# Layer norm's scaling on ScalarE one step later, and a new order of VectorE's work in a fused graph-network kernel

### What is the reference?

```python
# x: (16, 512, 128), adj: (16, 512, 512)
h = relu(bn(conv1d(x, conv1_w)))                 # one tap
h = bn(conv1d(h, conv2_w, pad=8))                # 17 taps
x_conv = relu(h + x)
s = x @ w_se.T + b_se                            # 3 columns
dist = sq[:, None] + sq[None, :] - 2 * s @ s.T
A = exp(-dist) * adj
x_nmp = A @ relu(x @ w_msg.T + b_msg)
gi, gh = concat(x_conv, x_nmp) @ w_ih.T + b_ih, x @ w_hh.T + b_hh
r, z = sigmoid(gi_r + gh_r), sigmoid(gi_z + gh_z)
n = tanh(gi_n + r * gh_n)
x = layernorm(x + (1 - z) * n + z * x)           # per node, over 128 features
x = layernorm(x + grouped_graph_conv(x[:, :25]))
```

### What does the change do?

ScalarE's scaling of a finished batch (four activations, the function `normalise` of the scalar block) goes from the end of a step into the middle of the next one, behind `mask_high` in even steps and behind `rows_high` in odd steps; its store goes one step later too, behind the copies of `left`. VectorE gets new orders. Odd steps: `result` ahead of `rows_val`; `rows_left` and `inner_low` ahead of `second_steps`. Even steps: the low part of the next x ahead of `stats`, `neighbours_low` ahead of `moments`. In the first batch `x_low` of the second batch comes ahead of the row weights, `outer` ahead of the weights' low part, the first sums of the convolution ahead of the masks, and ScalarE's first weight split ahead of the second `first_conv`. Nothing is computed that was not computed before, and nothing is left out.

```diff
@@ -607,7 +607,8 @@
...
             sp.dma_start(full(right[q][64 * q:64 * q + KD, :]), full(left[64 * q + 32:64 * q + 32 + KD, :])).then_inc(s_right[q], 16)
-    store(b - 1, (v + 1) % 2, n(0))
+    if not static(b, 1):
+        store(b - 2, v % 2, n(-1))
     if before(b, B - 2):
@@ -625,6 +626,7 @@
...
 sp.dma_start(ss[CC:CC + NG, :, :], g_b2.unsqueeze(1).broadcast_to([NG, PAIRS, D])).then_inc(s_bias, 16)
+store(B - 2, 0, B - 1)
 store(B - 1, 1, B)
@@ -1002,9 +1004,9 @@
...
     first_conv(o, 1, 0, ring[0])
-    first_conv(o, 2, 1, ring[1])
     act.wait_ge(s_w2d[0], 16)
     A(w0_h[:], wc2[:, 0::3, :], ACT.Copy).then_inc(s_whi, 1)
+    first_conv(o, 2, 1, ring[1])
     outer_high(o)
@@ -1064,6 +1066,7 @@
...
     mask_high(n)
+    normalise(0, n, -2)
     msg_high(1, n, 1)
@@ -1075,7 +1078,6 @@
...
     gates(n)
-    normalise(1, n, -1)
 
 def odd(b, v, n):
@@ -1087,6 +1089,9 @@
...
         rows_high(n, 0)
+    if not static(b, 1):
+        normalise(1, n, -2)
+    if more:
         msg_high(0, n, 1)
@@ -1108,8 +1113,6 @@
...
     gates(n)
-    if more:
-        normalise(0, n, -1)
 
 def step(b, v, n):
@@ -1370,21 +1373,21 @@
...
     x_low(0, z, 0)
+    x_low(0, z, 1)
     dve.wait_ge(s_wrowd, 16); dve.wait_ge(s_zero, 2)
...
     TT(wrow_l[:], wrow[:], full(wrow_h[:]), ALU.subtract).then_inc(s_w1s, 1)
-    x_low(0, z, 1)
     dve.wait_ge(s_brow, 32); dve.wait_ge(s_cst, 16)
...
     TT(ef[:, 0:2 * W3], hh[:, 0:2 * W3], hh[:, 2:2 * W3 + 2], ALU.subtract).then_inc(s_f, 1)
+    outer(o)
     dve.wait_ge(s_whi, 1)
     TT(w0_l[:], wc2[:, 0::3, :], full(w0_h[:]), ALU.subtract).then_inc(s_wlo, 1)
-    outer(o)
+    outer_low(o)
     rows_val(o, 0)
-    outer_low(o)
     dve.wait_ge(s_whi, 2)
@@ -1399,19 +1402,17 @@
...
     TT(u2[:, 0:G3 - 1, :], wc2[:, 0:TAPS - 2:3, :], wc2[:, 2::3, :], ALU.add).then_inc(s_wsum, 1)
+    dve.wait_ge(s_prm, 7); dve.wait_ge(s_out[0], 16); dve.wait_ge(s_out[1], 16)
+    dve.wait_ge(s_sum[0], 1)
+    STT(tiles(cv, 0), both(p_outer, TILE3), prm[:, P_H2:P_H2 + 1], tiles(xpad[:, 0:2], 0), ALU.mult, ALU.add).then_inc(s_w0, 1)
+    dve.wait_ge(s_whi, 3)
+    TT(w3_l[:], u3, full(w3_h[:]), ALU.subtract).then_inc(s_wlo, 1)
     neighbour_steps_first()
...
     TT(u1, u2, wc2[:, 1::3, :], ALU.add).then_inc(s_wsum, 1)
-    dve.wait_ge(s_whi, 3)
-    TT(w3_l[:], u3, full(w3_h[:]), ALU.subtract).then_inc(s_wlo, 1)
     inner(o)
...
     TT(u2, u2, wc2[:, 1::3, :], ALU.subtract).then_inc(s_wsum, 1)
-    mask(z, 0, 0)
-    mask(z, 0, 1)
-    dve.wait_ge(s_prm, 7); dve.wait_ge(s_out[0], 16); dve.wait_ge(s_out[1], 16)
-    dve.wait_ge(s_sum[0], 1)
-    STT(tiles(cv, 0), both(p_outer, TILE3), prm[:, P_H2:P_H2 + 1], tiles(xpad[:, 0:2], 0), ALU.mult, ALU.add).then_inc(s_w0, 1)
     dve.wait_ge(s_whi, 4)
@@ -1419,22 +1420,20 @@
...
     TT(w2_l[:], u2, full(w2_h[:]), ALU.subtract).then_inc(s_wlo, 1)
-    mask(z, 0, 2)
-    mask(z, 0, 3)
+    dve.wait_ge(s_sum[3], 1); dve.wait_ge(s_w0, 1); dve.wait_ge(s_w2, 1)
+    STT(tiles(cv, 0), both(p_outer, TILE3), prm[:, P_N6:P_N6 + 1], tiles(cv, 0), ALU.mult, ALU.add)
+    STT(tiles(cv, 1), both(p_outer, TILE3), prm[:, P_N3:P_N3 + 1], tiles(xpad[:, 0:2], 1), ALU.mult, ALU.add)
+    STT(tiles(cv, 2), both(p_outer, TILE3), prm[:, P_N23:P_N23 + 1], tiles(cv, 2), ALU.mult, ALU.add).then_inc(s_v, 1)
+    for c in range(CH):
+        mask(z, 0, c)
     for h in range(2):
...
     msg_sum(z, 1, R_MSG)
-    dve.wait_ge(s_sum[3], 1); dve.wait_ge(s_w0, 1); dve.wait_ge(s_w2, 1)
-    STT(tiles(cv, 0), both(p_outer, TILE3), prm[:, P_N6:P_N6 + 1], tiles(cv, 0), ALU.mult, ALU.add)
-    STT(tiles(cv, 1), both(p_outer, TILE3), prm[:, P_N3:P_N3 + 1], tiles(xpad[:, 0:2], 1), ALU.mult, ALU.add)
-    STT(tiles(cv, 2), both(p_outer, TILE3), prm[:, P_N23:P_N23 + 1], tiles(cv, 2), ALU.mult, ALU.add).then_inc(s_v, 1)
     dve.wait_ge(s_wgs, 1)
     TT(wg_l[:], wg, full(wg_h[:]), ALU.subtract).then_inc(s_wgs, 1)
-    x_low(0, z, 2)
-    x_low(0, z, 3)
     msg_low(1, z, 1)
@@ -1448,9 +1447,11 @@
...
     neighbours_low(z)
-    conv_low(z)
     dve.wait_ge(s_deg, 1)
     CP(dg[:, 0, :], p_gi[0:CC, 0:PAIRS]).then_inc(s_dg, 1)
+    conv_low(z)
+    x_low(0, z, 2)
+    x_low(0, z, 3)
     dve.wait_ge(s_dg, 1)
@@ -1477,13 +1478,13 @@
...
     add_first(n)
+    if before(b, B - 2):
+        x_low(v, n, 3)
     stats(n, -1)
...
     add_last(n)
+    neighbours_low(n)
     moments(n, -1)
-    if before(b, B - 2):
-        x_low(v, n, 3)
-    neighbours_low(n)
     conv_low(n)
@@ -1493,9 +1494,9 @@
...
     keep_share(v, n, -1)
+    result(n, -1)
     if more:
         rows_val(n, 0)
-    result(n, -1)
     if not more:
@@ -1503,9 +1504,9 @@
...
         inner(n)
+        rows_left(n, 0)
+        inner_low(n)
         second_steps(n)
-        inner_low(n)
-        rows_left(n, 0)
     else:
```

### What does the profiler show before the change?

One profiled execution on the slowest core, in us unless ns is written; L12 is line 12 of the kernel. 1 busy time (PEld: TensorE's weight loads), 2 busy tenths in 40 slices (PEclk: granted clock), 3 DMA queues, 4 the chain that ended last, 5 costly groups with the idle time before them and its releaser, 6 DMA issues. The chain is left out here.

```text
span 395.5 us, 6216 instructions
## 1 busy us (share of the span) xinstructions
PE 355.2 (90%) x1851; PEld 301.7 (76%) x1851; DVE 333.6 (84%) x612; ACT 230.1 (58%) x378; POOL 53.4 (14%) x92
## 2 busy tenths in 40 slices
PE   3778999999989997999899998989899989899994
PEld 2678777987789776977699777968698769776683
DVE  2799489898899979897999979997989799997536
ACT  3472085646847574837655684748483775456561
POOL 6000000402020201001020202020020206021113
PEclk9899999999999999999999999999999999999998
DMA  7603240050405040130405040403103040403101
GB/s 217 223 9 106 66 135 5 7 159 1 161 10 162 1 159 12 39 121 19 140 10 159 0 159 10 137 22 117 52 28 131 9 151 10 133 2 94 30 2 47
DMA packets 27339, 30.19 MB, mean 76 GB/s; under 512 B 3098, under 2 KB 16338, under 8 KB 27322
## 3 DMA queue, kind: packets, MB, share of 16 engines
q1 hardware_dynamic: 26860, 29.87, 23.5%
q10 hardware_dynamic: 462, 0.12, 0.1%
HBM read 24.84 MB, written 4.40 MB: 74 GB/s over the span
## 5 line engine op out<-in xcount | busy, mean ns | idle before, releaser
L966 ACT ACTIVATE am<-ring 128x512 f32<-128x512 f32 x56 | 33.3, 597 | 48.7 <-PE ring L640 48.3
L640 PE MATMUL p_outer<-t_h,w_h 128*128 128x344 f32 x137 | 46.1, 337 | 16.8 <-issue 12.3
L1187 POOL TENSOR_TENSOR rs<-base,cst 128x5 f32<-128x5 f32 x16 | 22.6, 1414 | 284.0 <-DVE base L1318 284.0
L1282 DVE TENSOR_TENSOR am<-am,adj 128x512 f32<-128x512 f32 x64 | 43.2, 723 | 3.3 <-ACT am L966 3.1
L640 PE MATMUL p_outer<-t_h,w_l 128*128 128x344 f32 x137 | 44.7, 327 | 0.0
L640 PE MATMUL p_outer<-t_l,w_h 128*128 128x344 f32 x137 | 44.7, 326 | 0.0
L640 PEld LDWEIGHTS p_outer<-t_h,w_h 128*128 128x128 f32 x137 | 26.3, 192 | 20.8 <-issue 19.5
L1467 DVE TENSOR_TENSOR am_l<-am,am_h 128x2048 fp32r<-128x2048 f32 x15 | 34.2, 2283 | 0.0
L640 PE MATMUL p_middle<-t_h,w_h 128*128 128x344 f32 x95 | 31.2, 328 | 0.0
L640 PE MATMUL ring<-right,left 128*128 128x512 f32 x62 | 25.4, 413 | 5.9 <-DVE n_l L1355 5.2
L640 PE MATMUL p_middle<-t_l,w_h 128*128 128x344 f32 x95 | 30.6, 322 | 0.0
(11 more groups left out here) (344 smaller groups left out, 966.5 us busy)
## 6 DMA issues: line engine op xcount, KB each, us to landing
adj<-adjT SPq DMA_DIRECT2D x64, 256.0 KB, 3.2
xpad<-xT SPq DMA_DIRECT2D x17, 256.0 KB, 3.7
out<-yoo SPq DMA_DIRECT2D x16, 256.0 KB, 2.4
wc<-w_c SPq DMA_DIRECT2D x2, 384.0 KB, 5.2
right<-left SPq DMA_DIRECT2D x15, 48.0 KB
wraw<-g_w SPq DMA_DIRECT2D x1, 640.0 KB
wc<-g_w SPq DMA_DIRECT2D x1, 640.0 KB, 4.4
wraw<-w_ih SPq DMA_DIRECT2D x1, 384.0 KB, 5.3
```

What stands on the lines that cost most here:

```text
L640: return nc.tensor.matmul(out_, w, x, start=start, stop=stop, skip_group_check=True)
L966: A(am[:, c, :], R_D[c][:], ACT.Exp).then_inc(s_e[c], 1)
L1187: TT(rs[:], base[:], cst[:, C_MH:C_MH + CH + 1], ALU.pow).then_inc(s_rs, 1)
L1282: TT(am[:, c, :], am[:, c, :], adj[:, c, :], ALU.mult).then_inc(s_am[c], 1)
```

### How long did it take before?

| | before |
|---|---|
| median of 3 runs | 396.77 us (395.34 to 398.51) |
| profiled execution, its own time | 397.28 us |
| its span | 395.5 us |
| PE (TensorE matmul) busy | 355.2 us, 90% |
| DVE (VectorE) busy | 333.6 us, 84% |
| ACT (ScalarE) busy | 230.1 us, 58% |
| POOL (GpSimd) busy | 53.4 us, 14% |
| granted TensorE clock, mean | 0.993 of full speed |

### What did the forecast say?

TensorE, 90% busy, was taken as the bound; gains of 8.4 us (odd steps), 2.4 us (even steps) and 4.0 us (prologue), less 0.5 us (tail), gave 14.3 us, to 382.5 us, range 376.5 to 390.5 us.

### Faster or slower?

Change in run time: -5.2%.

| | before | after |
|---|---|---|
| median | 396.61 us (4 runs, 395.34 to 398.51) | 376.11 us (4 runs, 375.85 to 376.18) |
| ratio, 95% interval | | 0.9478 (0.9439 to 0.9517) |
| span of the profiled execution | 395.5 us | 374.4 us |
| idle before stream 1 of odd steps, all | 9.4 us | 4.6 us |

A forecast was written before the change was run, and what follows sets the result against it.

The forecast's parts named there:

- That TensorE bounds the kernel: Whole kernel: TensorE, 90% busy and fed by VectorE at 84%, bounds it; the change is worth the TensorE idle time closed.
- The mechanism in odd steps: Odd steps: 1.65 us of scaling ahead of the candidate leaves VectorE idle 2.12 us, so inner_low reaches stream 1 late.
- The term for TensorE's stops at stream 1: Seven odd steps, head of stream 1: 1.2 of 1.4 us back in each, 8.4 us of 9.4 us in all.
- The term for TensorE's waits for n_l: Even steps: neighbours_low ahead of moments and an earlier mt return about half of 4.8 us of waits, 2.4 us.
- the sum for the steady steps: Odd and even steps with the tail: 8.4 us at stream 1 plus 2.4 us for n_l, less 0.5 us.
- the half microsecond that it took off for the tail: Tail: one more scaling on ScalarE, which has room, loses 0.5 us.
- The prologue: Before the steady steps: TensorE's stops of 2.9, 2.0 and 1.7 us ahead of its streams give back 4 of 6.6 us.
- The way to the slower side: Moved scaling delays VectorE's operands: half of 1.65 us shows in 14 steps, 408.3 us; slower by over 1%: chance 0.05.

### Why the forecast of 382.5 us missed 376.11 us

The main cause of the 20.5 us is that VectorE, which works in order, no longer stands behind ScalarE, above all in odd steps. With the layer norm's scaling and its store one step later and nothing else, the kernel took 385.8 us, 10.5 us less; with VectorE's odd order added 380.7 us, 15.2 us less in all; the first batch's new order gives the other 5. With the store alone one step later it took 396.0 us, no change, so it is the engines' order and not the DMA queue's.

Point by point:

- That TensorE bounds the kernel and the gain is idle time of it that closes: right in the main. TensorE was 90% busy before and 94% after, with the same work. Of the 21.1 us between the spans 16.7 us are idle time; 4.4 us are lower busy time, for which the forecast had no term.
- The mechanism in odd steps, the scaling ahead of ScalarE's candidate that leaves VectorE idle and makes the convolution's low part (inner_low) late for TensorE's stream 1: right. The scaling took 1.65 us there and VectorE's idle time was 2.12 us; it fell to 0.5 us.
- The term for TensorE's stops at stream 1, 8.4 us of 9.4 us back: too large. (It took 1.4 us for each of the seven; the one in step 1 was 0.9 us.) They fell to 4.6 us, 4.8 us back. 1.0 us stayed in step 1 and in three later odd steps, 0.17 us in the other three; the three later ones follow even steps in whose new order VectorE waited 1.26 us for GpSimd. With the old even order and the old first batch only 1.2 us stayed in all seven.
- The term for TensorE's waits for n_l, the low part of the aggregated neighbours, 2.4 us of 4.8 us back: too small as a wait (3.8 us came back) and yet worth nothing in time: with and without VectorE's order of even steps that closes it the kernel took 381.3 and 380.7 us.
- The step that failed is the sum for the steady steps, 8.4 + 2.4 us less 0.5 us for the tail, 10.3 us, where the change without the first batch's part measured 14.6 us and the traces of before and after show 12.7 + 2.3 us. It counted two waits of TensorE. The list of waits held more that hang on the same VectorE: 3.7 us ahead of the neighbour product (for mt, the message with its bias, and am_l, the low part of the weights A), 0.3 us each and 13 of them, of which 3.4 us closed, and 0.6 us for a copy of `left`. It also took a stop at its listed length, while the busy time of the same matmuls fell by another 2.6 us from step 1 on. Put together, 4.8 + 3.8 + 3.4 + 0.6 + 2.6 = 15.2 us, about the 15.0 us of the traces; the forecast had the first too large, the second too small and the last three at nothing. And the half microsecond that it took off for the tail was not lost: from step 13 on the kernel took 80.7 us where it had taken 83.0 us, of which 1.2 us is the last stop at stream 1.
- The prologue, 4.0 us of three stops of TensorE of 6.6 us in all: the stops were sized nearly right (they fell to 2.9 us, 3.7 us back), the gain was not. The traces show 6.1 us up to step 1, and the first batch's order was worth 4.8 us alone and 5.1 us on top of the rest. A fourth stop, 1.8 us for the low part of the second batch's x, was not counted and closed; 1.2 us of short new ones came; and TensorE's busy time fell by 1.8 us. Behind the stop of 2.95 us in the kernel before, the mean granted clock from 17.0 to 21.5 us was 0.62 of full speed, since most of that stretch ran at the lower level of 1.2 GHz; behind the 1.54 us of the kernel after it stayed at 1.00, 2.4 GHz. The Trainium skill (TensorE: Matmul & The Clock Gate, "The HAM clock gate") describes these two levels, with activity releasing the lower one. On the levels the traces agree: the 128x344 matmuls of stream 0 started 0.29 us apart in the slow stretch and 0.16 us apart elsewhere. But the clock hardly moved the start of step 1. In six kernels with the old first batch the mean granted clock from 12 to 48 us was between 0.95 and 0.86, and from the start of stream 0 to step 1 all took 37.5 to 37.8 us; with the new order it was 35.3 us. The rest of the gain in the prologue is that stream 0 starts at 13.3 us where those six started it at 16.1 to 17.3 us.
- The way to the slower side, the moved scaling showing on VectorE in 14 steps (408.3 us): it did not come. Where the scaling stands now ScalarE still waits, in even steps 0.57 us for mt behind it; in odd steps it takes up mt 0.4 us late, and still waits 0.20 us for VectorE one piece of work later.

What stays open: no run had the old first batch with the clock at 1.00 throughout. That the clock is worth little there, 0.3 us at most, is read from stretches with a mean between 0.86 and 0.95. The scaling was moved in even and odd steps together, and no run tells what each move brings; in the kernel with the scaling and store alone moved, the stop at stream 1 of odd steps fell from 1.4 to 0.7 us and the 0.3 us stop of even steps closed too.

### What carries over to other kernels?

An engine that works in order passes one late operand on to everything behind it: when its gap closes, all waits of the bounding engine that hang on it shrink together, so sum every wait that names it, short ones too, and add something for each restart (here some 0.1 us). Work that nobody awaits (here the scaling of a finished batch) belongs behind the operands that others await, even on an engine that is 58% busy. And a closed wait is not yet time: putting n_l ahead of the layer norm's moments saved 3.5 us of waits, brought 2.5 us back at stream 1, and changed nothing that could be measured (381.3 and 380.7 us), so look in the trace for what the displaced work feeds.

### What did the runs show of the hardware?

GpSimd's power of 128x5, which makes the reciprocal root of the variance, took twice as long in some steps as in others, and what decided was 0.1 us. In the kernel after, three of the even steps look like this (start, us):

```profile
85.44 1.22 DVE L1362 SCALAR_TENSOR_TENSOR c_l<-rz,c_h 128x1024 fp32r<-128x1024 f32 x1
85.55 2.13 POOL L1190 TENSOR_TENSOR rs<-base,cst 128x5 f32<-128x5 f32 x1 [16.43 <-DVE base L1321]
87.92 0.34 DVE L1327 TENSOR_SCALAR x<-yn,mv,rs 25x128 f32 x1 [1.26 <-POOL rs L1190]
```

and the others like this:

```profile
126.43 1.17 POOL L1190 TENSOR_TENSOR rs<-base,cst 128x5 f32<-128x5 f32 x1 [17.61 <-DVE base L1321]
126.48 1.23 DVE L1362 SCALAR_TENSOR_TENSOR c_l<-rz,c_h 128x1024 fp32r<-128x1024 f32 x1
127.82 0.34 DVE L1327 TENSOR_SCALAR x<-yn,mv,rs 25x128 f32 x1
```

Where VectorE's c_l of 1.22 us, the low part of the convolution's result, started first, the power ended about 1 us after c_l had ended, after 2.13 us; where the power started first it took 1.17 us and held nobody up. Each even step in which VectorE waited 1.26 us for it is followed by a stop of 1.0 us of TensorE at stream 1, and each without by one of 0.17 us, here and in the kernel that has all of the change but the first batch's part. That the one causes the other was read from these steps and not tested by a run.

What VectorE was doing decides it in every trace of this document. In the eight traces the power ran 128 times. 95 times it started inside a VectorE instruction with both inputs in SBUF (c_l, or a low part of x or of the convolution's input); it then took 1.38 to 2.16 us and ended 0.99 to 1.05 us after that instruction. The other 33 times it took 1.16 to 1.18 us, and five of these started inside n_l, which has one input in PSUM and one in SBUF. The Trainium skill (SBUF — State Buffer, "Who interferes with whom") says that a VectorE instruction with two SBUF inputs and a GpSimd instruction that reads SBUF share a port, which goes whole to the one that starts first; where VectorE was first, these durations agree. The other way round no row shows it: c_l took 1.23 us behind a power that had started 0.05 us earlier, and 1.22 us elsewhere. That the shared port is the cause was not tested by a run of its own.
